# Graph network kernel: a pause of GpSimd behind every gather instead of behind every second one

## The chip, the cores and the metric

The kernel runs on one core of a Trainium2 chip. The metric is the device time in microseconds of one execution; the median of three runs before the change was 14038.9 us (13997.67 to 14050.18).

## The reference

There are 12500 nodes with 32 features and 400000 edges, sorted by their target node `dst`. Four layers follow each other. Each takes the normed, rectified nodes h, gathers `h[src]` for every edge, computes a message, sums the messages by `dst`, and adds the sums to x:

```python
h = jnp.maximum(_layernorm(x, axis=-1), 0.0)
x = x + _L0_gnn_ref(h, edge_attr_32, src, dst)      # segment_sum(h[src] * pattern, dst) / degree + h
h = jnp.maximum(_layernorm(x, axis=-1), 0.0)
x = x + _L1_gnn_ref(h, edge_index, L1_gnn_Wq, L1_gnn_Wk, L1_gnn_Wv, L1_gnn_Wo)   # attention: segment max, exp, sums
h = jnp.maximum(_layernorm(x, axis=-1), 0.0)
x = x + _L2_gnn_ref(h, L2_gnn_W, src, dst)          # segment_sum(h[src], dst) @ W
h = jnp.maximum(_layernorm(x, axis=-1), 0.0)
x = x + _L3_gnn_ref(h, edge_index, edge_weight1, edge_attr_3, edge_attr_5, L3_gnn_W)  # tensor product with edge harmonics
```

## The kernel before

Edges are worked on in 125 chunks of 3200 (128 partitions by J = 25 columns of 32 features), five chunks (RING) to a turn, 25 turns (TURNS) to a layer. So each layer is one loop over 25 turns with five chunks written out in its body. The tiles of a chunk (`rows`, `idx`, `keep_in`, `edge_in`, `outs`) are rings of five.

The 25 columns of gathered rows `h[src]` come by two ways. `PE_COLS` (line 59) says how many of a chunk's columns TensorE makes: 8 in layers 0 and 2, 7, 7, 6, 6, 6 in layer 1, and 6, 6, 5, 5, 6 in layer 3. For each such column, called a tile, line 692 issues 14 matmuls of a one-hot matrix against the nodes, which stand in SBUF as `h_parts`; ScalarE widens the one-hot matrix to fp32r (lines 541, 548), and VectorE picks the right 32 of 448 results out of PSUM (lines 926 and 933, or 914 in layer 1) and writes them into `rows`. In layer 0 VectorE makes the one-hot matrices itself (line 889, a comparison of two inputs in SBUF).

The other 17 to 20 columns are gathered by GpSimd: line 493 is an indirect DMA that fetches for each of the 128 partitions one row of `h_table` in HBM, by the index in a column of `idx`. There are 9000 of them in the program: 17 a chunk in layers 0 and 2, 18 or 19 in layer 1, 19 or 20 in layer 3. Behind every second gather of a chunk (odd j) stands a pause: a memset of the tile `pace` (128 x 288 fp32), which nobody reads (line 499). It waits until the pause before it has ended; `pauses()` works out that number.

The order on each engine is the order in which its block is written. Before a chunk's gathers GpSimd waits until VectorE has turned the rows of the chunk five before (`rows_used`), and until the indices, which SyncE loads once those rows are used, have landed. A chunk's rows are used once all its gathers have landed and its tiles are picked: VectorE turns them with a transpose (line 1030 in layer 0, 1165 in layer 1, 1295 in layer 2, 1317 in layer 3), and then the messages and the running sums follow.

TensorE's tiles run a chunk ahead of the gathers' use, as far as the banks of PSUM reach (four in layers 0 and 2, two in layers 1 and 3). After a layer's loop GpSimd gathers per-node rows (line 511; behind layer 0 also lines 503 and 472), and the nodes are updated and normed, seven pieces one after the other.

Of the kernel before, what the change touches and what calls it, by code (L numbers as in the profile page):

```python
# [45 lines left out]
J = 25  # L46
CH = D * J
RING = 5
# [10 lines left out]
PE_COLS = ((8, 8, 8, 8, 8), (7, 7, 6, 6, 6), (8, 8, 8, 8, 8), (6, 6, 5, 5, 6))  # L59
# [8 lines left out]
START = 1  # L68
# [9 lines left out]
def gnn_kernel(nc, x_in, src_c, src_pe, dst_c, dst_p, dst_blocks, pattern_c, sh_c, wq, wk, wv, wo, w2, w3,  # L78
# [3 lines left out]
    TURNS = NCH // RING  # L82
# [28 lines left out]
    with ExitStack() as ctx:  # L111
        def sb(name, shape, dt=F32):
            return ctx.enter_context(nc.sbuf_tensor(name, shape, dt))

        def sem(name):
            return ctx.enter_context(nc.semaphore(name))
# [52 lines left out]
        pace = sb("pace", [P, PACE])  # L169
# [95 lines left out]
        pause_begun, pause_ended = sem("pause_begun"), sem("pause_ended")  # L265
# [3 lines left out]
        def use(l, t, more=0):  # L269

            return t + (l * TURNS + 1 + more)
# [8 lines left out]
        per_turn = [sum(c) for c in PE_COLS]  # L280

        def pauses(l, t, r, j):

            per_chunk = [[(J - n) // 2 for n in c] for c in PE_COLS]
            before = sum(TURNS * sum(per_chunk[k]) for k in range(l))
            return t * sum(per_chunk[l]) + (before + sum(per_chunk[l][0:r]) + j // 2 + START)

        tile_base = [sum(TURNS * per_turn[k] + PE_COLS[k][0] for k in range(l)) for l in range(LAYERS + 1)]

# [170 lines left out]
        @block.gpsimd  # L460
        def _(pool):
            pool.sem_inc(pause_ended, START)
            for l in range(LAYERS):
                if l == 0:
                    pool.wait_ge(keep_made, 1)
                if l == 1:

                    pool.wait_ge(q_zeroed, 16 * TURNS)
                    for q in range(PIECES):
                        pool.wait_ge(q_ready, q + 1)  # L470
                        for k in range(q * PT, (q + 1) * PT):
                            nc.gpsimd.indirect_dma_start(
                                out=q_edges[:, :], out_offset=bass.IndirectOffsetOnAxis(ap=begin_row[:, k:k + 1], axis=0),
                                in_=node_rows[:, k * D:(k + 1) * D], in_offset=None).then_inc(q_scattered, 16)

                    pool.wait_ge(first_loaded, 16)
                    pool.wait_ge(q_stored, 16 * PIECES)
                    nc.gpsimd.indirect_dma_start(
                        out=first_q[:, :], out_offset=None, in_=q_table[:, :],
                        in_offset=bass.IndirectOffsetOnAxis(ap=first_idx[:, :], axis=0)).then_inc(first_gathered, 16)  # L480
                    pool.wait_ge(first_gathered, 16)
                    pool.wait_ge(q_scattered, 16 * KT)
                    pool.dma_start(q_chunks[0, 0:P:D, 0:D], first_q[:, :]).then_inc(first_stored, 16)
                for a in range(2):
                    pool.wait_ge(h_stored[a], 16 * ((PIECES * (l + 1) + 1 - a) // 2))
                pool.wait_ge(parts_ready, PIECES * (l + 1))
                with pool.Fori(0, TURNS) as t:
                    for r in range(RING):
                        pool.wait_ge(rows_used[r], use(l, t, START - 1))
                        pool.wait_ge(idx_loaded[r], use(l, t) * 16)  # L490
                        pool.sem_inc(chunk_begun, 1)
                        for j in range(J - PE_COLS[l][r]):
                            nc.gpsimd.indirect_dma_start(  # L493
                                out=rows[:, r, j * D:(j + 1) * D], out_offset=None, in_=h_table[:, :],
                                in_offset=bass.IndirectOffsetOnAxis(ap=idx[:, r, j:j + 1], axis=0)).then_inc(rows_gathered[l % 2][r], 16)
                            if j % 2 == 1:
                                pool.wait_ge(pause_ended, pauses(l, t, r, j))
                                pool.sem_inc(pause_begun, 1)
                                nc.gpsimd.memset(pace[:, :], 0.0).then_inc(pause_ended, 1)  # L499
                if l == 0:  # L500
                    pool.wait_ge(block_ready, 1)
                    for k in range(KT):
                        nc.gpsimd.indirect_dma_start(
                            out=blocks[:, k, :], out_offset=None, in_=dst_blocks[:, :],
                            in_offset=bass.IndirectOffsetOnAxis(ap=end_row[:, k:k + 1], axis=0)).then_inc(block_gathered, 16)
                    pool.wait_ge(node_index_ready, 1)
                for r in range(RING):
                    pool.wait_ge(outs_stored[r], 16 * (l + 1) * TURNS + START)
                table, width = (attn, 2 * D) if l == 1 else (sums, D)
                for k in range(KT):  # L510
                    nc.gpsimd.indirect_dma_start(  # L511
                        out=node_rows[:, k * width:(k + 1) * width], out_offset=None, in_=table[:, :],
                        in_offset=bass.IndirectOffsetOnAxis(ap=end_row[:, k:k + 1], axis=0)).then_inc(node_gathered[k // PT], 16)
# [1027 lines left out]
```

## Time and profile before

| | |
|---|---|
| median of three runs | 14038.9 us |
| profiled execution | 14058.0 us, its span 14056.2 us |
| TensorE busy | 12632.7 us (90%) |
| GpSimd busy | 10733.3 us (76%) |
| VectorE busy | 9583.1 us (68%) |
| ScalarE busy | 3874.5 us (28%) |
| GpSimd's gathers, line 493 | 9000, 8629.6 us busy |
| GpSimd's pauses, line 499 | 4300, 1533.6 us busy |

PE stands for TensorE, DVE for VectorE, ACT for ScalarE, POOL for GpSimd. The busy time of a gather on GpSimd is that of its issue by the engine, not of its landing. "issue" is time in which an engine waited for nothing that the profile shows. The four layer loops fill the stretches 74 to 3034, 3437 to 6826, 7032 to 9948 and 10101 to 13886 us of the span; between them lies the work on the nodes.

### The profile page before, as it was taken

Reading aid. Unit: us, or ns where it says so; the run is one execution under the profiler, and the core shown is the slowest. Engines: PE = TensorE matmul, PEld = TensorE weight load, DVE = VectorE, ACT = ScalarE, POOL = GpSimd, SP = SyncE. Lnnn points to the kernel's source line nnn. Section 1 sums busy time; section 2 is a strip of 40 time slices with the busy share of each in tenths; the row PEclk is TensorE's granted clock in tenths of the full one; section 3 lists DMA queues with packets and bytes.
Section 4 is the critical chain, followed back from the end, with each engine's and each line's share of the span. In section 5 each row is a group of like instructions: output and inputs, shape, how many; then the busy total and the mean of one; then the engine's idle time right before and its main releaser. Section 6 shows DMA issues by size and latency. Waiting matters only on the chain.

```text
span 14056.2 us, 212054 instructions
## 1 busy us (share of the span) xinstructions
PE 12632.7 (90%) x57644; PEld 10521.5 (75%) x57644; DVE 9583.1 (68%) x13223; ACT 3874.5 (28%) x4265; POOL 10733.3 (76%) x13894
## 2 busy tenths in 40 slices
PE   7999999962999999999599999999599999999995
PEld 6998888851777777777399999999476667677664
DVE  7877777754777777777767777777566666666664
ACT  2333333321333333333233333333111111111111
POOL 6888888877888877777388888888688677677774
PEclk9999999985999999999799999999799999999998
DMA  5555555532444444444255555555333333333332
GB/s 171 183 173 169 169 169 171 171 110 55 129 129 128 127 126 127 127 126 128 68 146 143 144 143 143 142 142 144 78 90 89 84 88 85 85 88 88 85 88 54
DMA packets 1340210, 1723.32 MB, mean 123 GB/s; under 512 B 501933, under 2 KB 1145567, under 8 KB 1339647
## 3 DMA queue, kind: packets, MB, share of 16 engines
q10 hardware_dynamic: 705956, 1154.87, 26.1%
q1 hardware_dynamic: 327194, 407.86, 10.3%
q0 software_dynamic: 306880, 158.96, 8.0%
q14 instruction: 161, 1.31, 0.0%
q8 instruction: 19, 0.31, 0.0%
HBM read 1140.23 MB, written 580.36 MB: 122 GB/s over the span
## 4 chain that ended last, share of the span: by engine, by line
PE 56%; POOL 20%; DVE 14%; issue 9%; DVEq 0%; DMA 0%; POOLq 0%; ACT 0%; ACTq 0%; SPq 0%
PE psum L692 44%; POOL rows L493 14%; PE psum L775 8%; POOL pace L499 3%; POOL outs L511 2%; DVE psum L1200 2%; DVE rows L914 2%; DVE work L1197 2%; PE psum L766 2%; PE psum L740 1%; DVE work L1342 1%; PE psum L688 1%; DVE work L1317 1%; DVE outs L1203 1%; DVE psum L1199 1%
## 5 line engine op out<-in xcount | busy, mean ns | idle before, releaser
L493 POOL DMA_INDIRECT rows<-h_table,idx x9000 | 8629.6, 959 | 2791.9 <-issue 1523.8
L692 PE MATMUL psum<-h_parts,one_hot 128*128 128x448 f32 x49406 | 10556.2, 372 | 67.2 <-ACT one_hot L541 47.7
L692 PEld LDWEIGHTS psum<-h_parts,one_hot 128*128 128x128 f32 x49406 | 9272.6, 189 | 984.2 <-ACT one_hot L541 62.6
L548 ACT ACTIVATE one_hot<-keys 128x896 fp32r<-128x896 bf16 x2533 | 2359.2, 950 | 6084.9 <-PE psum L692 4455.3
L926 DVE TENSOR_TENSOR tile_rows<-psum,h_mask 128x448 f32<-128x448 f32 x2722 | 1687.0, 620 | 1339.6 <-PE psum L692 1107.3
L933 DVE TENSOR_REDUCE rows<-tile_rows 128x32 f32<-128x448 f32 x2722 | 1677.7, 616 | 58.8
L775 PE MATMUL psum<-work,bd_t 128*128 128x512 f32 (+1 forms) x3500 | 1359.0, 514 | 227.9 <-DVE work L1325 132.4
L499 POOL MEMSET pace<- 128x288 f32 x4300 | 1533.6, 357 | 2.2
L1325 DVE TENSOR_TENSOR work<-psum,work 128x800 f32<-128x800 f32 x875 | 862.7, 988 | 912.6 <-PE psum L766 855.1
L775 PEld LDWEIGHTS psum<-work,bd_t 128*128 128x128 f32 x3500 | 654.7, 193 | 752.2 <-issue 441.7
L914 DVE TENSOR_REDUCE rows<-psum 128x32 f32<-128x448 f32 x807 | 502.8, 623 | 748.6 <-PE psum L692 698.1
L541 ACT ACTIVATE one_hot<-work 128x896 fp32r<-128x896 bf16 x506 | 482.7, 954 | 1121.3 <-DVE work L889 1121.3
L541 ACT ACTIVATE one_hot<-bit_hot 128x896 fp32r<-128x896 bf16 x506 | 482.6, 954 | 919.5 <-DVE bit_hot L889 919.5
L747 PE MATMUL psum<-work 128*128 128x512 f32 x1500 | 524.1, 499 | 0.0
L511 POOL DMA_INDIRECT outs<-sums,end_row x294 | 293.2, 997 | 287.6 <-DMA sums<-outs 176.4
L688 PE MATMUL psum<-work 128*128 128x448 bf16 x807 | 292.8, 363 | 237.1 <-DVE work L906 151.9
L747 PEld LDWEIGHTS psum<-work 128*128 128x128 f32 x1500 | 284.2, 189 | 210.3 <-issue 179.7
L1030 DVE STREAM_TRANSPOSE psum<-rows 128x800 f32<-128x800 f32 x125 | 128.1, 1025 | 455.5 <-DMA rows<-h_table,idx 455.5
L766 PE MATMUL psum<-work,sel 120*128 120x512 bf16 x1750 | 426.3, 336 | 0.0
L688 PEld LDWEIGHTS psum<-work 128*128 128x128 bf16 x807 | 78.1, 97 | 431.2 <-DVE work L906 205.4
L1165 DVE STREAM_TRANSPOSE work<-rows 128x800 f32<-128x800 f32 x125 | 214.6, 1717 | 142.8 <-DMA rows<-h_table,idx 108.9
L889 DVE TENSOR_TENSOR bit_hot<-keys,target 128x896 bf16<-128x896 int16 x506 | 309.9, 613 | 1.2 <-DMA hots<-bit_hot 1.0
(202 smaller groups left out, 5995.4 us busy)
## 6 DMA issues: line engine op xcount, KB each, us to landing
keys<-hots ACTq DMA_DIRECT2D x2542, 224.0 KB
keep_in<-keep_flat SPq DMA_DIRECT2D x2000, 100.0 KB
sums<-outs ACTq DMA_DIRECT2D x375, 400.0 KB
rows<-h_table,idx POOLq DMA_INDIRECT x9000
hots<-bit_hot ACTq DMA_DIRECT2D x506, 224.0 KB
hots<-work ACTq DMA_DIRECT2D x506, 224.0 KB
attn<-outs ACTq DMA_DIRECT2D x125, 800.0 KB
edge_in<-pattern_c SPq DMA_DIRECT2D x125, 400.0 KB
```

The source lines that it names most:

```text
L493: nc.gpsimd.indirect_dma_start(out=rows[:, r, j * D:(j + 1) * D], out_offset=None, in_=h_table[:, :], in_offset=bass.IndirectOffsetOnAxis( ...
L499: nc.gpsimd.memset(pace[:, :], 0.0).then_inc(pause_ended, 1)
L541: nc.scalar.activation(one_hots[i % LOOK[l]][:, :, :], bit_hots[i % BIT_BUFS[l]], ACT.Copy).then_inc(one_hot_cast, 1)
L548: nc.scalar.activation(one_hots[i % LOOK[l]][:, :, :], loaded_hots[i % BIT_BUFS[l]], ACT.Copy).then_inc(one_hot_cast, 1)
L692: last = nc.tensor.matmul(banks[TILE_BANKS[l][b]][:, 0:H0 * D], one_hots[hot][:, h1, :], h_parts[:, part, h1 * H0 * D:(h1 + 1) * H0 * D], ...
L747: last = nc.tensor.matmul(acc_wide[:, cols], mz_parts[:, part, :], rows_in[:, cols], start=(part == 0), stop=(part == 2))
L766: last = nc.tensor.matmul(bcast[n % 2][:, cols], sel[0:SH_ROWS, n, :], shT[r][:, cols], start=True, stop=True)
L775: last = nc.tensor.matmul(acc_wide[:, cols], bd_t[:, n, :], weighted[n % 4][:, cols], start=(n == 0), stop=(n == PRODUCTS - 1))
L914: nc.vector.reduce_max(rows[:, chunk % RING, j * D:(j + 1) * D], banks[TILE_BANKS[l][b]][:, 0:H0 * D].rearrange("p (f h) -> p f h", f=D), ...
L926: nc.vector.tensor_tensor(tile_rows[:, :].rearrange("p (f h) -> p f h", f=D), banks[TILE_BANKS[l][b]][:, 0:H0 * D].rearrange("p (f h) -> p ...
L933: nc.vector.reduce_sum(rows[:, chunk % RING, j * D:(j + 1) * D], tile_rows[:, :].rearrange("p (f h) -> p f h", f=D), axis=AX_X).then_inc(p ...
L1325: nc.vector.tensor_tensor(weighted[n % 4], bcast[n % 2], hT, ALU.mult).then_inc(weighted_ready, 1)
```

## The change

The condition `if j % 2 == 1` goes, so that a pause stands behind every gather, and `pauses()` counts the pauses accordingly: in a chunk as many as gathers, J less the tiles.

```diff
@@ -281,9 +281,8 @@
         def pauses(l, t, r, j):

-            per_chunk = [[(J - n) // 2 for n in c] for c in PE_COLS]
-            before = sum(TURNS * sum(per_chunk[k]) for k in range(l))
-            return t * sum(per_chunk[l]) + (before + sum(per_chunk[l][0:r]) + j // 2 + START)
+            before = sum(TURNS * (RING * J - per_turn[k]) for k in range(l))
+            return t * (RING * J - per_turn[l]) + (before + sum(J - PE_COLS[l][k] for k in range(r)) + j + START)
@@ -493,10 +492,9 @@
                             nc.gpsimd.indirect_dma_start(
                                 out=rows[:, r, j * D:(j + 1) * D], out_offset=None, in_=h_table[:, :],
                                 in_offset=bass.IndirectOffsetOnAxis(ap=idx[:, r, j:j + 1], axis=0)).then_inc(rows_gathered[l % 2][r], 16)
-                            if j % 2 == 1:
-                                pool.wait_ge(pause_ended, pauses(l, t, r, j))
-                                pool.sem_inc(pause_begun, 1)
-                                nc.gpsimd.memset(pace[:, :], 0.0).then_inc(pause_ended, 1)
+                            pool.wait_ge(pause_ended, pauses(l, t, r, j))
+                            pool.sem_inc(pause_begun, 1)
+                            nc.gpsimd.memset(pace[:, :], 0.0).then_inc(pause_ended, 1)
```

On GpSimd, at the border of layer 0's first and second chunk, the order before was this (`rows` the gathered rows, `pace` the tile of the pause, `idx_loaded1` the indices of the second chunk):

```order
L493 DMA rows<-h_table,idx 128x32 x2
L497 REGISTER_ALU
L499 MEMSET pace 128x288 [waits pause_ended]
L493 DMA rows<-h_table,idx 128x32
L493 DMA rows<-h_table,idx 128x32 [waits rows_used1,idx_loaded1]
L493 DMA rows<-h_table,idx 128x32
L497 REGISTER_ALU
L499 MEMSET pace 128x288 [waits pause_ended]
```

With the change the same place on GpSimd reads as follows; the gathers are now on line 492 and the pauses on line 497:

```order
L497 MEMSET pace 128x288 [waits pause_ended]
L492 DMA rows<-h_table,idx 128x32
L495 REGISTER_ALU
L497 MEMSET pace 128x288 [waits pause_ended]
L492 DMA rows<-h_table,idx 128x32 [waits rows_used1,idx_loaded1]
L495 REGISTER_ALU
L497 MEMSET pace 128x288 [waits pause_ended]
L492 DMA rows<-h_table,idx 128x32
```

No gather follows a gather any more: each has a register instruction and a pause behind it, at the border of two chunks too. The gathers themselves keep their order, and no other engine's order changes.

## Rows read from the trace of the kernel before

**Rows 1.** The page, part 4: the chain that ended last, shares by engine and line.

```profile
PE psum L692 44%; POOL rows L493 14%; PE psum L775 8%; POOL pace L499 3%; POOL outs L511 2%; DVE psum L1200 2%; DVE rows L914 2%; DVE work L1197 2%; PE psum L766 2%; PE psum L740 1%; DVE work L1342 1%; PE psum L688 1%; DVE work L1317 1%; DVE outs L1203 1%; DVE psum L1199 1%
```

**Rows 2.** Busy time by stretch, the four loops: stretch, length, engines (count), clock, DMA share, GB/s.

```profile
74.00:3034.00 2960.00, 2893.81 (x14192) 2644.78 (x14193) 2274.86 (x3667) 959.48 (x1006) 2452.08 (x3125) 1.00 0.54 170
3437.00:6826.00 3389.00, 3127.31 (x13846) 2495.97 (x13847) 2446.17 (x2528) 1242.96 (x1434) 2603.72 (x3450) 0.99 0.45 126
7032.00:9948.00 2916.00, 2913.58 (x14112) 2652.25 (x14111) 2050.95 (x3390) 925.67 (x1011) 2381.83 (x3125) 1.00 0.56 142
10101.00:13886.00 3785.00, 3558.27 (x15015) 2636.67 (x15015) 2342.53 (x2763) 667.01 (x702) 2713.53 (x3600) 0.98 0.33 87
```

**Rows 3.** The chain of waits cut to the loops of layers 0, 1 and 2.

```profile
by line: POOL rows L493 63.8%; issue 23.2%; POOL pace L499 12.3%; POOLq L498 0.6%; POOLq L487 0.1%; POOLq L497 0.0%; POOLq L490 0.0%; POOLq L491 0.0%
...
by line: PE psum L692 46.4%; DVE rows L914 7.0%; DVE psum L1200 7.0%; DVE work L1197 6.9%; issue 6.5%; PE psum L740 5.0%; PE psum L688 4.0%; DVE outs L1203 3.7%; DVE psum L1199 3.7%; DVE psum L1167 3.7%; DVE work L1165 2.6%; DVE work L906 1
...
by line: PE psum L692 99.9%; DVE psum L1261 0.1%; DVE psum L1295 0.0%; DVE tile_rows L926 0.0%; issue 0.0%; DVE rows L933 0.0%; DVEq L1260 0.0%
```

**Rows 4.** Timeline of GpSimd, end of layer 0's loop: start, duration, instruction, [idle before].

```profile
3031.72 0.94 POOL L493 DMA_INDIRECT rows<-h_table,idx  x1 [0.30 <-issue]
3032.66 0.35 POOL L499 MEMSET pace<- 128x288 f32 x1
3033.18 0.95 POOL L493 DMA_INDIRECT rows<-h_table,idx  x1 [0.17 <-issue]
3034.44 0.94 POOL L503 DMA_INDIRECT work<-dst_blocks,end_row  x1 [0.30 <-issue]
```

**Rows 5.** Groups of GpSimd's instructions, loops 0 to 3: busy us, mean ns, idle before.

```profile
L493 POOL DMA_INDIRECT rows<-h_table,idx x2125 | 2099.1, 988 | 580.9 <-issue 342.7 <-POOL pace L499 164.4 <-DMA idx<-src_c 73.8
L499 POOL MEMSET pace<- 128x288 f32 x1000 | 355.7, 356 | 0.5
...
L493 POOL DMA_INDIRECT rows<-h_table,idx x2325 | 2204.9, 948 | 681.0 <-issue 394.7 <-POOL pace L499 170.2 <-DMA idx<-src_c 112.4
L499 POOL MEMSET pace<- 128x288 f32 x1125 | 402.0, 357 | 0.6
...
L493 POOL DMA_INDIRECT rows<-h_table,idx x2125 | 2026.7, 954 | 548.4 <-issue 342.7 <-POOL pace L499 164.2 <-DMA idx<-src_c 41.4
L499 POOL MEMSET pace<- 128x288 f32 x1000 | 357.9, 358 | 0.5
...
L493 POOL DMA_INDIRECT rows<-h_table,idx x2425 | 2298.9, 948 | 981.6 <-issue 443.6 <-DMA idx<-src_c 357.9 <-POOL pace L499 180.0
L499 POOL MEMSET pace<- 128x288 f32 x1175 | 418.1, 356 | 0.6
```

**Rows 6.** Waits of GpSimd in layer 0's loop: us in total, times, longest.

```profile
POOL rows L493 <- issue: 342.7, 1125, 0.3
POOL rows L493 <- POOL pace L499: 164.4, 999, 0.2
```

**Rows 7.** Waits of VectorE in layer 0's loop, the longest.

```profile
DVE psum L1030 <- DMA rows<-h_table,idx: 450.8, 96, 6.8
```

**Rows 8.** Single lines: duration min/median/max, first and last start (gathers of layers 1, 2; turns).

```profile
L493 POOL DMA_INDIRECT rows<-h_table,idx x2325: 938/948/1130, 3437.4 to 6721.2; - x194
L493 POOL DMA_INDIRECT rows<-h_table,idx x2125: 940/950/1184, 7032.9 to 9921.3; - x194
...
L1030 DVE STREAM_TRANSPOSE psum<-rows x125: 1017/1026/1030, 140.1 to 3035.5; 128x800 f32<-128x800 f32 x125
L1165 DVE STREAM_TRANSPOSE work<-rows x125: 1674/1718/1747, 3463.0 to 6825.3; 128x800 f32<-128x800 f32 x125
L1295 DVE STREAM_TRANSPOSE psum<-rows x125: 1015/1018/1019, 7080.2 to 9946.8; 128x800 f32<-128x800 f32 x125
```

**Rows 9.** Timeline of layer 0: a slow gather, and the comparison on VectorE beside it.

```profile
2013.65 1.38 POOL L493 DMA_INDIRECT rows<-h_table,idx  x1 [0.30 <-issue]
...
2013.60 0.62 DVE L889 TENSOR_TENSOR work<-keys,target 128x896 bf16<-128x896 int16 x1
```

## The prediction

> **What bounds the kernel now.** The page's chain of waits gives the matmuls of line 692 44% and the gathers of line 493 14% [rows 1]. That mean mixes four layer loops, so the second view is the table of the four loop stretches [rows 2]: in the loops of layers 0 and 2 the matmuls are busy 98% and 99.9% of the stretch, in those of layers 1 and 3 92% and 94%. The third is the chain of waits cut to each loop [rows 3]. In layer 0 it is GpSimd alone (gathers 63.8%, pauses 12.3%, issue 23.2%), although TensorE is 98% busy there; in layer 2 it is TensorE with 99.9%; in layer 1 it runs through TensorE and VectorE. So the question per loop is how much slack GpSimd has.
>
> The timeline of GpSimd [rows 4] shows its rhythm. A gather that follows a gather starts 0.30 us after it ("issue"). A pause starts as the gather before it ends, and the gather behind the pause starts 0.17 us after the pause. The last gather of layer 0's loop is followed by line 503 on the same engine with the same 0.30 us: what the loop loses on GpSimd is lost to the program.
>
> The groups of GpSimd's instructions, loop by loop, give the durations [rows 5] and its waits the gaps [rows 6]: in layer 0, 342.7 us over 1125 gather-to-gather gaps is 0.305 us each, and 164.4 us over 999 is 0.165 us behind a pause.
>
> With these, GpSimd's own time in a loop, waiting for nobody: layer 0, 2099.1 + 355.7 + 342.7 + 164.4 = 2962 us, against a stretch of 2960: no slack. VectorE waits there 450.8 us for gathered rows in 96 of 125 chunks [rows 7]. Layer 2, 2026.7 + 357.9 + 342.7 + 164.2 = 2892 us; its first gather starts at 7032.9 and the last ends at 9922.3, which is 2889 us [rows 8]. GpSimd never waits inside this loop either: it runs as fast as it can, and that happens to be TensorE's pace (2914 us). The only slack is a lead: the last gather ends 24.5 us before its rows are turned (9946.8), while in layer 0, where VectorE waits, the distance is 1.4 us (3034.1 to 3035.5) [rows 4, 8]. Layer 1: the idle time is 681.0 us, 112.4 of which is waiting for indices, so GpSimd's own time is about 2205 + 402 + 569 = 3176 us, against 3362 us between the first and the last turn of line 1165 [rows 5, 8]; it is ahead and is held back by the ring of five chunks. Layer 3: 2299 + 418 + 624 = 3341 of 3785 us [rows 2, 5].
>
> **The change.** Pauses go from one behind every second gather to one behind every gather: 9000 - 4300 = 4700 more, 1125 in layer 0, 1200 in layer 1, 1125 in layer 2, 1250 in layer 3 (2125, 2325, 2125 and 2425 gathers less 1000, 1125, 1000 and 1175 pauses [rows 5]). Nothing else moves; the gathers, their data and the four other engines' programs stay.
>
> Each added pause stands where a gather-to-gather gap stood. It brings its 0.356 us and the 0.165 us behind it, and it takes away the 0.305 us gap: 0.356 + 0.165 - 0.305 = **0.216 us net**. The ends of that price: nothing, if the gather behind it were shortened by as much, and 0.52 us, if the gap stayed too. Both sequences stand in the trace about a thousand times per loop [rows 6], and the timeline's single gaps equal the means, so I take 0.216. The wait on the earlier pause's end costs nothing: it was issued a gather (0.95 us) before, and the pauses of before start with no idle time (0.5 us in a thousand [rows 5]). What is queued behind a pause on GpSimd is the next gather, and who waits for it is the turn of the rows on VectorE (lines 1030, 1165, 1295, 1317).
>
> Layer 0: 1125 x 0.216 = **+243 us**, all on the path, since GpSimd bounds the loop and goes on with line 503.
>
> Layer 2: 1125 x (0.358 + 0.164 - 0.305) = +245 us on GpSimd, 3134 us in all against TensorE's 2914. The lead shrinks from 24.5 to 1.4 us first, and that hides 23 us: **+222 us**. TensorE's matmuls, which ran in one piece, now stop once a chunk with their four banks full.
>
> Layer 1: GpSimd needs 2325 x (0.948 + 0.357 + 0.165) = 3418 us from 3437.4 on, so the last gather ends at about 6855 and its rows are turned at 6856; before it was 6825.3 [rows 5, 8]. The slack is used up, and about **+30 us** are left. This is the term with the smallest margin (3418 us against the 3388 from the first gather to the last turn): it can be 0, if chunk and gathers overlap better, and some 60 if the uneven turns (18 gathers in two chunks, 19 in three, with 7 and 6 tiles on TensorE) make each side wait in turn.
>
> Layer 3: 2425 x 1.470 = 3565 us, against 3785 for the stretch [rows 2, 5]. The 270 us added stay under TensorE's and VectorE's work but for the first chunk, which has nothing behind which to hide: 10 x 0.216 = **+2 us**. If that cover were gone, it would cost the 270.
>
> Between the loops (lines 472, 503, 511) no pause is added.
>
> Sum: 243 + 30 + 222 + 2 = 497 us. The profiled execution took 14058 us (span 14056), so 14555 by its measure. It lies 19 us above the median of the runs, 14039; against that median the forecast is 14039 + 497 = **14536 us**, 3.5% slower.
>
> **A rule weighed against the rows.** Layer 0's gathers take 0.988 us in the mean where those of the other loops take 0.948 to 0.954 [rows 5]. The row of a slow one (1.38 us from 2013.65) begins 0.05 us after a comparison of line 889 with two inputs in SBUF, which runs until 2014.2 [rows 9]: the gather is held until that ends, and then takes its usual time. About 81 us of the loop are that (2125 x 0.038). The Trainium skill, "SBUF — State Buffer", Who interferes with whom, says that a VectorE instruction with two SBUF inputs contends with a GpSimd instruction that reads SBUF and not with one that only writes. By that rule the pauses are not held themselves, and the 81 us stay as long as the same share of gathers begins inside a comparison: 8 comparisons of 0.62 us in a chunk of 25.6 us instead of 23.7. The same page, SBUF: two separate sides, says of a VectorE instruction in a two-port mode that whichever of the two engines starts first blocks the other for the whole instruction; if the comparisons were such, pauses would be held as well, and the second rival below is what that would do.
>
> **Rivals.**
> 1. *Layer 2 has slack that the trace hides.* For it: the chain there is TensorE's to 99.9% [rows 3]. If GpSimd only kept pace with TensorE, the 222 us go: 14314 us. Against it: its only wait in the loop is the 41.4 us before the first gather, and all its gaps are the same 0.305 and 0.165 [rows 5]. Chance 0.04.
> 2. *The port decides.* More instructions on GpSimd meet line 889's 1000 comparisons. If each held GpSimd for the 0.43 us that the slow gather shows (1.38 - 0.95), that is 430 us in place of 81: +349, 14885 us. Chance 0.04.
> 3. *The gap stays beside the pause* (0.52 us per added pause). Layer 0 +585; layer 2 1125 x 0.52 - 23 = +562; layer 1, 3176 + 1200 x 0.52 = 3800 against the 3388, +412; layer 3, 3341 + 1250 x 0.52 = 3991 against 3785, about +200; 15800 us. Every gather behind a pause speaks against it. Chance 0.02.
> 4. *TensorE's clock falls in the new stops.* In layers 1 and 3, where it is 92 and 94% busy, the granted clock was 0.99 and 0.98 [rows 2]; layer 2 would be 93% busy, and 2914 / 0.98 = 2973 us still fits under GpSimd's 3134. From 0.93 down it decides; at 0.85 layer 2 takes 3428 (+294 more) and layer 0, with about as many matmuls, 3405 instead of 3203: 15030 us. Chance 0.03.
> 5. *The other side: not slower.* One mechanism: with wider spacing the descriptor work of a gather behind a pause gets shorter. It decides once the gather is 0.216 us shorter than 0.95, that is at 0.73; then 14039 us, and below that the kernel is faster. The rows show 0.95 behind a pause and 0.94 behind a gather [rows 4]. That the pauses do nothing for the time because nobody waits for GpSimd is refuted by layer 0's chain. Chance 0.02.
>
> **How the numbers follow.** The forecast has 0.85. Its own spread: the net price per pause to 0.02 us (x 3450 in the loops that pay, 70 us), layer 1 from 0 to 60, layer 0's held gathers from 0 to about twice their 81 us, together about +/-90. The range 14440 to 14630 us holds that and leaves out about 0.2. A difference below 0.5% (70 us) can't be told from none here. Slower by more than that holds in cases 1 to 4 and the forecast: 0.97; within 0.5%: 0.02; faster: 0.01.
>
> **What would show it.** In the profile after: 9000 pauses (busy about 3210 us), almost no gather-to-gather gap in the loops, some 8900 gaps of 0.165 us behind pauses. Layer 0's gathers from 74 to about 3277. Layer 2: from the first to the last gather 3134 us, line 1295 waiting for DMA rows in nearly all chunks, as line 1030 does now. Layer 1: line 1165 waiting for rows in part of the chunks, first to last turn about 3392 us. Layer 3: the same 3785 us. I am wrong if layer 2's loop stays at 2914 us (rival 1), if gathers are longer than 0.99 us (2), if gaps of 0.30 stand beside the pauses (3), if the granted clock of a loop is under 0.93 (4), or if gathers behind pauses shrink (5).

## The result, and the profile after

The kernel with the change took 14808.2 us (median of 8 runs, 14803.9 to 14818.7); before it, in the same session, 14033.0 us (8 runs, 13987.7 to 14084.8). The ratio is 1.0553, 95% interval 1.053 to 1.0576: 775 us slower, where 497 were forecast. The direction was right, the size was not, and 14808 lies outside the range of 14440 to 14630.

The page of the kernel after, from its parts 1, 3, 4 and 5. L492 is now the gather and L497 the pause:

```profile
span 14821.1 us, 226154 instructions
...
q14 instruction: 668, 5.47, 0.1%
...
POOL 41%; issue 32%; PE 20%; DVE 5%; POOLq 1%; DMA 0%; DVEq 0%; ACT 0%; SPq 0%; ACTq 0%
...
L492 POOL DMA_INDIRECT rows<-h_table,idx x9000 | 8665.3, 963 | 1967.9 <-POOL pace L497 1536.0
...
L497 POOL MEMSET pace<- 128x288 f32 x9000 | 3213.3, 357 | 17.7 <-issue 13.0
```

The chain is GpSimd's now, where it was TensorE's [rows 1]. 9000 pauses take 3213 us, as forecast (3210). The line that the prediction does not look at is q14, the queue that fetches instructions: 668 packets, where the page before has 161.

By stretch, the four loops after (the columns of [rows 2]):

```profile
74.00:3368.00 3294.00, 3016.62 (x14189) 2713.09 (x14190) 2271.49 (x3667) 958.96 (x1006) 2870.93 (x4250) 0.97 0.48 154
3771.00:7280.00 3509.00, 3175.31 (x13849) 2535.97 (x13849) 2458.30 (x2528) 1242.98 (x1434) 3041.83 (x4651) 0.97 0.44 122
7488.00:10692.00 3204.00, 2988.36 (x14110) 2702.07 (x14108) 2072.61 (x3389) 925.54 (x1010) 2778.94 (x4250) 0.97 0.51 130
10846.00:14650.00 3804.00, 3566.01 (x15011) 2641.67 (x15010) 2342.31 (x2763) 666.71 (x702) 3162.88 (x4850) 0.98 0.33 87
```

Against [rows 2] that is +334, +120, +288 and +19 us, 761 of the 765 by which the profiled span grew; the forecast had +243, +30, +222 and +2. So 264 us are missing from it, about 90 in layer 0, 90 in layer 1, 66 in layer 2 and 17 in layer 3.

Where they are, GpSimd's waits show. First layer 0's loop, then layer 2's:

```profile
POOL rows L492 <- POOL pace L497: 361.3, 2100, 0.8
POOL rows L492 <- DMA idx<-src_c: 74.2, 1, 74.2
POOL rows L492 <- issue: 60.0, 24, 6.2
...
POOL rows L492 <- POOL pace L497: 364.2, 2100, 0.6
POOL rows L492 <- issue: 58.5, 24, 4.5
```

The gap behind a pause is 0.172 us (361.3 / 2100), close to the 0.165 of [rows 6]. Beside it there is something that [rows 6] do not have: 24 waits for "issue" of 2.5 us each in the mean. 25 turns have 24 jumps back to the loop's start, and these waits are at the jumps. The timeline of GpSimd at the longest of layer 2 shows the first gather of the next turn 4.50 us late (the median of the 24 is 2.20):

```profile
7611.76 0.95 POOL L492 DMA_INDIRECT rows<-h_table,idx  x1 [0.17 <-POOL pace L497]
7612.71 0.35 POOL L497 MEMSET pace<- 128x288 f32 x1
7617.57 0.95 POOL L492 DMA_INDIRECT rows<-h_table,idx  x1 [4.50 <-issue]
7618.52 0.35 POOL L497 MEMSET pace<- 128x288 f32 x1
7619.03 0.95 POOL L492 DMA_INDIRECT rows<-h_table,idx  x1 [0.16 <-POOL pace L497]
```

The packets of q14 lie at the same places. At each of the 24 jumps of layer 2 the trace has one that starts 0.05 us after the end of the turn's last gather and one 2.28 us after it, and the next gather starts 2.55 us after it (medians).

The waits of VectorE for gathered rows, all layers, are those of [rows 7] and more:

```profile
DVE psum L1028 <- DMA rows<-h_table,idx: 861.2, 116, 10.1
DVE psum L1293 <- DMA rows<-h_table,idx: 295.2, 109, 5.0
DVE work L1163 <- DMA rows<-h_table,idx: 184.1, 54, 113.2
```

Layers 0 and 2 wait for rows in nearly every chunk and layer 1 in 54 of 125, as forecast.

### The profile page after: what moved, and what is told of

Read it like the earlier page. It is cut to its first block, busy times and chain, and to the rows that moved or that the text cites. A ratio compares the mean times of both kernels' runs of the same rounds, so it can differ in the third digit from the quotient of the medians.

```text
span 14821.1 us, 226154 instructions
## 1 busy us (share of the span) xinstructions
PE 12888.0 (87%) x57644; PEld 10686.9 (72%) x57644; DVE 9615.2 (65%) x13223; ACT 3874.6 (26%) x4265; POOL 12436.6 (84%) x18594
## 4 chain that ended last, share of the span: by engine, by line
POOL 41%; issue 32%; PE 20%; DVE 5%; POOLq 1%; DMA 0%; DVEq 0%; ACT 0%; SPq 0%; ACTq 0%
POOL rows L492 22%; POOL pace L497 16%; PE psum L690 12%; PE psum L773 7%; POOL outs L509 2%; PE psum L764 2%; DVE work L1340 1%; DVE work L1315 1%; POOLq L496 1%; POOL q_edges L471 1%; POOL work L501 1%; DVE tile_rows L924 0%; DVE work L1323 0%; DVE rows L931 0%; DVE outs L1347 0%
## 5 line engine op out<-in xcount | busy, mean ns | idle before, releaser
L690 PE MATMUL psum<-h_parts,one_hot 128*128 128x448 f32 x49406 | 10810.8, 377 | 490.0 <-ACT one_hot L539 259.0
L690 PEld LDWEIGHTS psum<-h_parts,one_hot 128*128 128x128 f32 x49406 | 9437.9, 192 | 1496.9 <-ACT one_hot L539 310.3
L492 POOL DMA_INDIRECT rows<-h_table,idx x9000 | 8665.3, 963 | 1967.9 <-POOL pace L497 1536.0
L497 POOL MEMSET pace<- 128x288 f32 x9000 | 3213.3, 357 | 17.7 <-issue 13.0
L1028 DVE STREAM_TRANSPOSE psum<-rows 128x800 f32<-128x800 f32 x125 | 128.2, 1026 | 861.2 <-DMA rows<-h_table,idx 861.2
L1293 DVE STREAM_TRANSPOSE psum<-rows 128x800 f32<-128x800 f32 x125 | 128.2, 1026 | 295.3 <-DMA rows<-h_table,idx 295.2
```

The lines of the kernel that those rows point to most:

```text
L492: nc.gpsimd.indirect_dma_start(out=rows[:, r, j * D:(j + 1) * D], out_offset=None, in_=h_table[:, :], in_offset=bass.IndirectOffsetOnAxis( ...
L690: last = nc.tensor.matmul(banks[TILE_BANKS[l][b]][:, 0:H0 * D], one_hots[hot][:, h1, :], h_parts[:, part, h1 * H0 * D:(h1 + 1) * H0 * D], ...
```

## Experiments

The theory, F below: a loop's body on GpSimd became too long, 349 to 397 instructions in place of 214 to 247 (each pause adds a register instruction, a semaphore increment and the memset), so that its code is fetched anew at every turn. A turn in the traces has just these numbers of GpSimd instructions. "Packets" are those of q14 in the stretch of a loop. Each run is given with its ratio to the kernel before on the same chip.

**The same pauses with a short body.** The wait for the pause before becomes a wait on a constant:

```diff
-                            pool.wait_ge(pause_ended, pauses(l, t, r, j))
-                            pool.sem_inc(pause_begun, 1)
+                            if done > 0:
+                                pool.wait_ge(pause_ended, done)
                             nc.gpsimd.memset(pace[:, :], 0.0).then_inc(pause_ended, 1)
+                            done += 1
+                    pool.wait_ge(pause_ended, done)
+                    pool.sem_clear(pause_ended)
```

> The changed kernel, a pause behind every gather, with the same memset, but the number that a pause waits for is a constant: the semaphore is cleared at the end of every turn. The register instruction and the increment of pause_begun go with it, and the loop bodies on GpSimd are 180, 196, 180 and 204 instructions long instead of 349, 381, 349 and 397. Gathers, pauses and waits on the pause before stay. Theory F (the long body costs a stop of about 2.5 us at each jump back and 0.5 us once inside): the first gather of a turn follows in 0.2 to 0.4 us, layer 0's loop takes 3225 us instead of 3294, layer 2's 3133 instead of 3202, the instruction queue moves below 200 packets instead of 668, and the whole takes 14009 + 500 = 14510 us (14470 to 14560), ratio 1.036. Rival M (pauses slow gathers or VectorE down through their number): ratio 1.055 as before.

Measured: 14656.9 us, ratio 1.0444 (1.0402 to 1.0486). Layer 2's loop, its waits and its packets:

```profile
POOL rows L492 <- issue: 378.9, 2124, 1.8
...
q14 instruction: 7, 0.06, 0.0%
```

The packets are gone and so are the stops of 2.2 us and more; but the ratio is neither the 1.036 of F nor the 1.055 of M, and the time lies above F's range of 14470 to 14560. The rest has a cause of this run's own: the longest wait, 1.8 us, stands at the jump. The 24 jumps have 1.34 us each in the mean in layers 0 and 1 and 1.40 in layer 2, 0.17 of it the usual gap, so waiting for the last pause and clearing the semaphore costs about 1.2 us a turn, 28 us a loop. Layer 0 has 3223 us from first to last gather, which is the forecast's 3203 and these 28, less some 4 us by which its gathers were shorter (0.986 us) and 4 us that stay open.

**The same with the length back.** Two semaphore increments more behind each pause, for which nobody waits (350, 382, 350, 398 instructions, still no register work):

```diff
                             done += 1
+                            pool.sem_inc(pause_begun, 1)
+                            pool.sem_inc(pause_begun, 1)
```

> The run before it, with two semaphore increments more behind each pause, for which nobody waits: the bodies are 350, 382, 350 and 398 instructions long again, with no register work. Theory F: 668 packets or so of the instruction queue, the stops at the jump back return (1 to 2.5 us), ratio 1.045 to 1.056 (14640 to 14790 us). Rival W (the register instructions and waits on registers cost the time, not the length): ratio 1.036 as a_short.

Measured: 14917.6 us, ratio 1.0628 (1.0585 to 1.0671). Layer 2:

```profile
POOL rows L492 <- issue: 457.4, 2124, 4.5
...
q14 instruction: 128, 1.05, 0.1%
```

Instructions that do nothing cost 261 us. That this is about the 264 that the forecast missed is partly chance: the stops at the jumps make 57 to 62 us of it in each of the layers 0 to 2, 175 us, and the rest is spread over gathers and gaps (in layer 2 some 40 longer gaps, which come up again at the end). W (register work) falls: there is no register work in this run. M (the number of pauses) falls too: the pauses are as many as in the run before. The ratio is above the range given, since the clearing's 1.2 us come on top of the fetch instead of beside it (the jumps take 3.7 to 3.9 us in layers 0 to 2).

**The length without the pauses.** The kernel before, three increments behind each gather that has no pause:

```diff
+                            else:
+                                for _ in range(3):
+                                    pool.sem_inc(pause_begun, 1)
```

> The kernel before, its pauses as they were, with three semaphore increments that nobody waits for behind each gather that has no pause, so that the loop bodies on GpSimd are as long as in the changed kernel (349, 381, 349, 397 instructions). Theory F: a gap of some 2 us and more at each jump back to the loop's start, about 70 us in each of the four loops of GpSimd; layer 0 pays all of it, layer 2 some 50 (its lead of 24.5 us is used up first), layers 1 and 3 hide it: 14039 + 120 = 14160 us (14110 to 14230, more if the increments themselves lengthen the 0.305 us between two gathers). Theories M and W: no gap at the jump, 14039 us within 0.3%, unless the increments lengthen each gap, which the gaps in the timeline would show.

Measured: 14067.0 us, ratio 1.0055 (1.0033 to 1.0078). Layer 2's loop:

```profile
POOL rows L493 <- issue: 360.2, 1149, 1.2
...
q14 instruction: 128, 1.05, 0.1%
```

The packets return (668 in the whole run) and so do stops, but smaller ones: 0.85 us at the jump in layer 2 and 1.7 in layer 0, each with the usual 0.3 in it. The forecast of +120 us was too high: layer 2 hides its 13 us in the lead of its rows, and the 33 us of layer 0 do not show either, since its gathers took 0.970 us in the mean in place of 0.988 in this profile. So the price of a fetch is not fixed. The packets' times show why it is smaller here: in layer 2 the first one starts 1.6 us before the end of the turn's last gather (median), where it starts 0.05 us after it in the changed kernel and 1.5 us after it in the run with the length put back. The second packet follows in all three after 2.2 to 2.6 us, so the fetch is about as long; but in this run most of it runs beside that last gather, which has no pause behind it.

**Where is the border?** Single increments behind some gathers of the kernel before, for bodies of 250, 280, 259 and 261 instructions.

> The kernel before with a few such increments, single ones, that bring the four loop bodies on GpSimd to 250, 280, 259 and 261 instructions (before: 214, 237, 214, 247). Theory F with its border between 250 and 259: no gap over 0.6 us inside layer 0's loop, gaps at the jump back in layers 1, 2 and 3, GpSimd's layer 2 loop 24 x 2.3 = 55 us longer, some 30 of it in the end time: 14070 us (14050 to 14100). Theory F with a border above 280: nothing anywhere, 14039. A cost that grows with every instruction instead of at a border: all four loops longer by a few us each.

Measured: 14048.2 us, ratio 1.0005 (0.9983 to 1.0027). Packets in the loops of layers 0, 1 and 2, in that order:

```profile
q14 instruction: 8, 0.07, 0.0%
...
q14 instruction: 129, 1.06, 0.1%
...
q14 instruction: 7, 0.06, 0.0%
```

250 and 259 instructions stay, 280 are fetched each turn, and layer 1 has the slack to hide it. A border between 250 and 259 is refuted. Each length was tried at one place only, which matters below.

**Without any pause.** The condition of the kernel before becomes `if False:`.

> The kernel before without any pause (body 94 to 106 instructions). If a pause costs 0.216 us net on GpSimd and does nothing else, GpSimd needs 2125 x (0.95 + 0.305) + 80 = 2750 us in layer 0 and 2670 in layer 2, both under TensorE's 2900: layer 0 ends 30 to 50 us sooner, layer 2 stays at 2914, the others stay: 13995 us (13970 to 14040). The rival, that the pauses protect something (denser gathers slow the other transfers or VectorE down): slower than 14039, layer 2's matmuls no longer in one piece.

Measured: 13982.9 us, ratio 0.9976 (0.996 to 0.9992), 26 us less than the kernel before on this chip (14009.2). The time is as expected, the way to it is not. Layer 0 takes 2902 us from first to last gather in place of 2960, and TensorE bounds it now (95% of its chain). But GpSimd did not come down to 2750 us: it has only two gaps over 0.45 us in this loop, and its gathers take 1.058 us in the mean in place of 0.988. In the trace 988 of them begin inside a comparison of line 889, where it was 409 in the kernel before; these take 1.19 us in the mean, the others 0.95. Layer 0's gathers without pauses:

```profile
L493 POOL DMA_INDIRECT rows<-h_table,idx x2125 | 2248.6, 1058 | 727.3 <-issue 653.3 <-DMA idx<-src_c 74.0
```

Nor can the 58 us be put down to the pauses. A run further below leaves all pauses in place and changes VectorE only behind layer 2; in its profile layer 0 takes 2903 us too, its gathers 0.961 us, and TensorE bounds it. Its chain there:

```profile
by line: PE psum L692 95.4%; POOL rows L493 2.0%; issue 0.9%; DVE work L998 0.5%; POOL pace L499 0.4%; PE psum L707 0.4%; DMA idx<-src_c 0.1%; ACT one_hot L541 0.0%; PE psum L711 0.0%; DVE bit_hot L889 0.0%; DVE work L889 0.0%; POOLq L498 0
```

So layer 0 of the kernel before stands on the edge between GpSimd and TensorE, and single executions fall on either side.

**A short pause.** The run with the short body (`a_short` in the expectation), with `PACE = 8` in place of 288.

> a_short with a pause of 128x8 instead of 128x288, so of about 0.07 us by the small memsets at the program's start (0.10 to 0.12 us). If the gap behind a pause stays 0.165 us and the gap between gathers does not come back, a gather and its pause take 0.95 + 0.1 + 0.165 = 1.22 us, less than the 1.255 without a pause: GpSimd is under TensorE in all loops, 13980 us like the kernel without pauses (13950 to 14020). Rival: there is a least distance of gathers of 1.255 us, then 1.255 us too. The end time is the same in both; the start times tell them apart.

Measured: 13956.9 us, ratio 0.993 (0.9902 to 0.9959). GpSimd in layer 2's loop:

```profile
L497 POOL MEMSET pace<- 128x8 f32 x2125 | 266.1, 125 | 0.9
```

The start times, which were to tell the two cases apart:

```profile
7000.79 0.95 POOL L492 DMA_INDIRECT rows<-h_table,idx  x1 [0.18 <-issue]
7001.73 0.13 POOL L497 MEMSET pace<- 128x8 f32 x1
7002.04 0.95 POOL L492 DMA_INDIRECT rows<-h_table,idx  x1 [0.18 <-issue]
7002.98 0.13 POOL L497 MEMSET pace<- 128x8 f32 x1
7003.30 0.95 POOL L492 DMA_INDIRECT rows<-h_table,idx  x1 [0.18 <-issue]
```

The gathers start 1.255 us apart (median), just as two gathers without a pause between them do in the kernel before, and not 1.22. The gap behind the pause is 0.185 us here, where it was 0.165 behind the long pause: it has grown by what was lacking. That is what the rival, a least distance of 1.255 us, says; with one length of short pause it is not shown that the two numbers do more than agree.

**Columns moved to GpSimd.** Without pauses GpSimd has time over, so this is the kernel without pauses and one column less on TensorE in four of five chunks of layers 0 and 2:

```diff
-PE_COLS = ((8, 8, 8, 8, 8), (7, 7, 6, 6, 6), (8, 8, 8, 8, 8), (6, 6, 5, 5, 6))
+PE_COLS = ((8, 7, 7, 7, 7), (7, 7, 6, 6, 6), (8, 7, 7, 7, 7), (6, 6, 5, 5, 6))
```

> The kernel without pauses, with 8, 7, 7, 7, 7 instead of 8 columns a chunk on TensorE in layers 0 and 2. GpSimd needs 17.8 x 1.255 = 22.3 us a chunk (plus about 0.6 in layer 0 for gathers held by the comparisons of VectorE), TensorE 7.2 x 2.9 = 20.9. In layers 0 and 2 GpSimd then bounds: 125 x 22.9 = 2865 and 125 x 22.3 = 2790 us instead of 2902 and 2828 between the first and last gather: about 70 us less in all, 13910 us (13870 to 13960). Rival: VectorE or the transfers, now denser, give less: 13983 as without the shift.

Measured: 13590.3 us, ratio 0.9682 (0.9643 to 0.9721), with over five times the gain expected over the kernel without pauses. And 180 us of it are in layer 3, where nothing is changed. Layer 3's stretch of the kernel before has packets, although GpSimd's body there is 247 long, and VectorE stops in it twice a turn for nothing that the profile shows, for 3.6 and 3.0 us, with a packet starting within each stop or at its end; in this run both are gone. Before, and then after the "..." this run:

```profile
q14 instruction: 123, 1.01, 0.1%
DVE h_mask L898 <- issue: 81.6, 23, 4.1
DVE tile_rows L926 <- issue: 70.9, 33, 3.6
...
q14 instruction: 7, 0.06, 0.0%
```

VectorE's body in layer 3 has 284 instructions in both. What differs is where it lies: its code before that loop is 39 instructions shorter here, since fewer tiles are picked in layers 0 and 2.

**Place alone.** Three runs with increments on VectorE ahead of layer 3's loop: the kernel before with 89 of them, the kernel without pauses with 89, and the last kernel (`g_cols` in the expectations) with 39, which takes its gain in place back.

```diff
+            for _ in range(89):
+                v.sem_inc(pause_begun, 1)
             link(nc.vector.memset(last_of(O), 0.0))
```

> The kernel before, with 89 semaphore increments, for which nobody waits, on VectorE between layer 2's node work and the start of layer 3's loop. They move the loop of layer 3 on VectorE, 284 instructions long and itself unchanged, by 89 places in the program. In the kernel without pauses layer 3's gathers took 3676 us and the instruction queue moved some 106 packets there; with the columns shifted (g_cols), whose VectorE code before that loop is 39 instructions shorter, 3496 us and no packets, although layer 3's work is the same. Theory P (where a loop's body lies in the program decides whether its code is fetched again at every turn; 89 more is the same place as 39 fewer, in steps of 128): layer 3's loop falls from 3757 to about 3575 us, no packets there, the whole 13860 us, ratio 0.987. Rival C (the shifted columns themselves made layer 3 faster): 14040 us, ratio 1.000.

> The kernel without pauses, with the same 89 increments. Theory P: 13983 - 183 = 13800 us, ratio 0.984; what g_cols (13590) has beyond it, some 210 us, is then what the shifted columns bring. Rival C: 13983 as without them.

> g_cols (no pauses, 8, 7, 7, 7, 7 columns on TensorE in layers 0 and 2) with 39 such increments on VectorE at the same point, which puts layer 3's loop back to the place it has in the kernel before. Theory P: the packets return, layer 3's loop takes 3757 us again, the whole 13590 + 183 = 13770 us, ratio 0.981. Rival C: 13590, ratio 0.968.

Measured: the kernel before with 89, 13826.6 us, ratio 0.9848 (0.9809 to 0.9887); without pauses with 89, 13802.9 us, 0.9807 (0.9775 to 0.9839); the moved columns with 39, 13774.8 us, 0.9795 (0.9765 to 0.9825). The line that turns layer 3's rows, in the kernel before and with the 89 increments, and the packets there with them:

```profile
L1317 DVE STREAM_TRANSPOSE work<-rows x124: 1698/1734/1767, 10158.3 to 13884.7; 128x800 f32<-128x800 f32 x124
...
L1319 DVE STREAM_TRANSPOSE work<-rows x124: 1697/1732/1783, 10103.8 to 13651.5; 128x800 f32<-128x800 f32 x124
...
q14 instruction: 5, 0.04, 0.0%
```

From 3726 to 3548 us from the first to the last turn of rows: 89 instructions that do nothing take 179 us out of layer 3, and 39 put them back (13775, where 13770 was expected). Rival C is refuted. The pair without pauses says the same, 13983 - 13803 = 180 us; the kernel before fell by more because its layer 0 took 2903 us in this profile, as said above. The steps of 128 in the expectation are not shown, only one bad place and two good ones. What the moved columns bring by themselves is 13803 - 13590 = 213 us, and that is still three times the 70 expected. 122 us of it are in layer 2: the expectation took the 2828 us between first and last gather for the loop, but TensorE needed its 2914 there, and the loop lasted until then.

**Place on GpSimd.** Is it then length or place in the changed kernel? The changed kernel, whole, with 90 or 180 increments at the very start of GpSimd's program:

```diff
             pool.sem_inc(pause_ended, START)
+            for _ in range(90):
+                pool.sem_inc(pause_begun, 1)
```

> The changed kernel, with 90 semaphore increments for which nobody waits at the very start of GpSimd's program, which moves all its four loops by 90 places; loops, pauses and gathers are untouched. Open so far: whether the stops at the jump back (some 70 us in each loop) come from the length of the bodies alone or from where they lie. Length alone (349 to 397 instructions are too many anywhere): as the changed kernel, 14808 us, ratio 1.055, about 668 packets of the instruction queue. Place (as for VectorE's loop of 284 in layer 3): in at least one of the four loops the stops and the packets go, and about 70 us with them: 14740 or less, ratio 1.050 or less. The Trainium skill, Runtime: NRT & Kernel Launch, Instruction fetch mechanics, says that an engine other than TensorE holds 512 instructions in two pages of 256 and that a taken branch to a target outside them has to fetch it; by that rule a body of 349 fits or not according to its place.

> The same with 180 increments. Length alone: 14808 us again. Place: the loops in which the stops are gone are others than with 90 or with none, and the end time moves by about 70 us for each of the loops of layers 0, 1 and 2 that changes sides.

Measured: with 90, 14709.2 us, ratio 1.0458 (1.0427 to 1.0488), 405 packets; with 180, 14843.4 us, ratio 1.0552 (1.0521 to 1.0582), 646 packets. With 90, layer 2's waits, and then the packets in the loops of layers 2 and 1:

```profile
POOL rows L494 <- POOL pace L499: 368.6, 2124, 0.6
POOL rows L494 <- DMA idx<-src_c: 41.4, 1, 41.4
...
q14 instruction: 7, 0.06, 0.0%
...
q14 instruction: 129, 1.06, 0.1%
```

The 24 waits for "issue" are gone in layer 2, and in layer 0 as well (8 packets; 3227 us from first to last gather in place of 3293); layers 1 and 3 keep theirs. With 180 all four loops have them, as length alone would have it, so it is the run with 90 that decides. The two bodies of 349 instructions stay with 90 and are fetched at every turn with none and with 180. Bodies of 381 and 397 were fetched at all three places tried. Length alone is refuted, for GpSimd too.

The Trainium skill, "Runtime: NRT & Kernel Launch", Instruction fetch mechanics, says that an engine holds its instructions in two pages of 256 (TensorE four times as many), fetches ahead only in sequence, and that a taken branch to a page outside them has to fetch it first. The runs agree as to the kind: the stop is at the jump back, and place decides. They agree for TensorE as well: in layer 1 of the kernel before its body has over 1100 instructions (13846 matmuls and as many weight loads in 25 turns [rows 2]), and the stretch has 8 packets of q14 and 4 of the other instruction queue, q8. Which place is good for a body of 349 is not known, and stays open.

## Why the prediction was off

- *GpSimd bounds layer 0 and, without waiting, keeps pace in layer 2*: right for the profile it was read from. Rival 1 (14314 us) is refuted: line 1293 waits for rows in 109 of 125 chunks. That layer 0 had "no slack" was narrower than it looked: in another execution TensorE bounds it at 2903 us.
- *0.216 us net per added pause*: nearly right. With the jumps' stops away (90 increments at the start), layer 0's gathers took 3227 us against the 3203 forecast and layer 2's 3145 against 3134, which makes 0.23 us per pause in layer 2 and 0.24 in layer 0. The gap behind a pause was 0.172 us instead of 0.165, some 16 us in 2100; rival 3 (0.52 us) is far off.
- *"Nothing else moves"*: this is the step that failed. The price of a pause ("it brings its 0.356 us and the 0.165 us behind it") counts only what the engine executes, and the code around it was put at nothing without a reason. A pause is also three instructions in a body that is run 25 times. The other engines' programs did stay; GpSimd's own grew from 214 to 349 instructions a turn in layers 0 and 2, and was fetched anew at each jump. 2.5 us less the usual 0.17, 24 times, is 56 us in each loop that GpSimd bounds, 169 us in layers 0 to 2 together. That is about two thirds of the 264 missing; without it the kernel would have taken some 14640 us (14808 - 169), 10 us above the range. It was not among the rivals. The order shown ahead of the prediction had the clue, a register instruction and a memset behind every gather.
- *Layer 1, +30 us, the smallest margin*: +120. 58 us of the rest are the jumps' stops (62.3 us in 26 waits, less the usual gap), 22 the longer gaps (0.175 us), 12 the gathers and pauses, 0.003 and 0.002 us longer each. Since the slack was used up, all of it showed.
- *Layer 0's held gathers*: 0.998 us mean in place of 0.988, 22 us more, a quarter of the 81 us that they cost before. The pauses were not held: 508 of the 2125 in layer 0 began inside a comparison, and they took 0.356 us in the mean like the others. The rule of the Trainium skill, "SBUF — State Buffer", Who interferes with whom, which the prediction weighs, agrees with that. Rival 2 would have been +349. The prediction's reading of its slow gather is a little off: held until the comparison ends (0.57 us) and then its usual 0.95 would be 1.52 us, and the row has 1.38. In layer 0 of the kernel before, gathers with 0.5 to 0.6 us of a comparison before them take 1.38 us (median of 52), with 0.2 to 0.3 us 1.03 (121) and with under 0.1 us 0.95 (37), so they are held some 0.14 us less than the comparison lasts.
- *Layer 3, +2 us*: +19. GpSimd now needs 3.6 of 3.8 ms there, and the cover is thin. The fetches on GpSimd are hardly the cause: in the run with the short body the first to the last turn of rows takes 3741 us there, in the changed kernel 3744 and in the kernel before 3726. Where the 17 us come from stays open.
- *The granted clock* fell from 1.00 to 0.97 in layers 0 and 2, where TensorE now stops in the chunks (busy 92 and 93%), and from 0.99 to 0.97 in layer 1; the matmuls took 2988 us in layer 2 instead of 2914. That is under GpSimd's 3204 and cost nothing, as rival 4 says for anything above 0.93.

By loop, then: 56 + 22 + 16 = 94 of the 91 us missing in layer 0; 58 + 22 + 12 = 92 of 90 in layer 1; 55 + 20 (gaps) - 4 (gathers) = 71 of 66 in layer 2. A part of the longer gaps stays without a cause: some 40 gaps of 0.64 us in layer 2. They are there with 128 packets and, with the 90 increments, with 7, so they are not the fetch. With the short body they are not there, and with its length put back by increments they are there again, so they are not the register work either.

## What to carry to other kernels

Count the instructions of a loop body before and after a change, on every engine, and look at the instruction queue's packets by loop: here packets in each turn came with stops on the engine whose body they fetched, 0.9 to 2.5 us at each jump back on GpSimd and 6.5 us a turn on VectorE. If the engine has slack the stop is free, and if it bounds, it costs once per turn; shortening the body, or moving it by some dozens of instructions ahead of it, can take it away. And a pause, or any filler, on the engine that bounds is paid in full less the gap that it fills: try the kernel without it. But compare medians of several executions: 58 us of layer 0 came and went here with nothing changed in it.

## What was not expected of the hardware

- VectorE's loop of layer 3 lost about 7.5 us a turn (179 us over 24 jumps) to its place in the program, in the kernel as it was. 89 instructions that do nothing took 1.3% off the whole.
- Semaphore increments that nobody waits for are free on GpSimd behind a gather (a gap of 0.305 us with three of them between two gathers, as without), but waiting for the last pause and clearing its semaphore costs some 1.2 us.
- Two indirect gathers in a row on GpSimd start 1.255 us apart, and a memset of 0.125 us between them does not change that.
- Without pauses the gathers of layer 0 fell into step with VectorE's comparisons: 988 of them began inside one, in place of 409, and their mean rose from 0.988 to 1.058 us.
- The fastest kernel of the study is the one without pauses and with columns moved to GpSimd: 13590 us, 3.2% under the kernel before.
